# Decoder layer on eight cores: content scores in eight 64x32 tiles, cross scores on row halves, and a new order on every engine

## The chip, the cores and the metric

One Trainium2 chip; the kernel runs on 8 of its NeuronCores, one batch element on each, with no traffic between them. The metric is the device time of the slowest core in microseconds. TensorE does matmuls and transposes and writes PSUM; VectorE (DVE), ScalarE (ACT) and GpSimd (POOL) do the rest, and SyncE (SP) issues the DMAs. PSUM has eight banks of 128 x 512 f32.

## The reference

All in float32; each core has x of 256 tokens x 256 features and a context of 120 tokens.

```python
x = x + attn(layernorm(x))     # 16 heads of 16: softmax(Q K^T / 4 + Q rel_emb^T) V, then Wo
                               # rel_emb[i, j] = rel_table[clip(j - i + 128, 0, 256)]
x = x + xattn(layernorm(x), ctx)   # 16 heads, 120 keys; e / (1 + sum e), e = exp(s - max)
x = x + soft_moe(layernorm(x))     # below
# soft_moe: xn = rmsnorm(x) * gamma; sn = rmsnorm(slot_embeds) * slot_gamma   (8 experts x 128 slots)
# logits = xn . sn; dispatch = softmax over tokens; combine = softmax over the 1024 slots
# slots = dispatch^T xn; h = gelu(slots w1 + b1) (1024 wide); eo = h w2 + b2; out = combine eo
```

## The kernel before

Five engine programs are written out by hand; semaphores alone order them against each other, and each engine runs its own list in order. Where f32 accuracy is needed at speed, a tensor is kept as two rounded halves (`Halves`, hi and lo) and `split_matmul` (L108 to L112) makes three matmuls of them, one instruction each. A plain f32 matmul is two instructions.

**Self-attention scores.** A step g of 0 to 15 (`PAIRS`) takes two blocks of 8 query positions (s = 0, 1). For a block, 16 heads x 8 positions fill the 128 rows of the output and 256 keys its columns, so one step fills one bank. `scores(g)` (L1060) makes, for each s, the relative part with one `split_matmul` of the block's queries by position against a shifted window of the relative table (`rel`), and adds the content part with two plain matmuls in tiles of 128x64 (L1074): one for each chunk of 8 heads, with `q_by_head`, in which each head's 16 features are nonzero only in its own 8 columns. Score banks are 0 and 1 in turn, so step g waits for the exponentials of g - 2.

**A step's way on.** `maximum(g)` (DVE, L753), `exponentials(g)` (ACT, L516, two instructions with their sums), `inverse(g)` (DVE, L760), `normalise(g)` (POOL, L371), `transpose_prob(g)` (TensorE, L1098, four transposes), `copy_prob(g)` (DVE L771, or ACT L554 for the steps in `ACT_COPIES`), then `contexts` (L1125, tiles of 128x32). `prob` has four places (`ROWS`), so exponentials(g) waits for the transposes of g - 4. The transposes stand `LAG` = 2 steps behind their scores, between two scores. Between the steps lie: the second half of the queries by position (`mask_queries` on POOL, L1037, L483, L743), the values, the context's keys and values, and the slots' way: squares (ACT), roots (POOL L420), a scaling of `slot_emb` by its inverse norm and gamma (DVE, L827, eight instructions), transposes (L1153) and their split into halves (L585, L832).

**Cross-attention.** Steps 16 to 23 take 4 heads each: one plain matmul (L1077) of 128 rows, tile 128x128, against `k_by_head`, in which each of 8 heads is masked. 16 to 19 belong to token tile t = 0, 20 to 23 to t = 1. `contexts`, `projection` (L1143), `residual` and the next layer norm follow for each t.

**Routing and experts.** `col_logits`, softmax over columns and its halves, `fill_slots`, the row softmax and its transposes (`transpose_combine`), which `split_combine` (DVE L931, after ACT's L662) makes into halves. `outputs(e)` waits for `comb_ready` >= 1, so for split_combine(0). The experts then run `hidden(e)` (L1342) and `outputs(e - 1)` in turn, with `mix`. SP holds the loads of experts 2 to 4 until `s_psum` has 16 and `ctx_psum` 2.

## Time and profile before

| | |
|---|---|
| median of 3 runs | 181.4 us (181.34 to 182.11) |
| the profiled execution's own time | 181.07 us |
| its span, slowest core | 179.3 us (cores 176.8 to 179.3) |
| TensorE matmul busy | 168.2 us (94%) of 1420 instructions |
| DVE, ACT, POOL busy | 104.7, 105.5, 88.9 us |

The span runs from the first to the last instruction of the slowest core; about 1.8 us lie around it. Matmuls overlap in TensorE's pipeline, so the busy time of TensorE is not a sum of work: the distance between starts tells what an instruction costs. The granted clock is given in tenths of full speed or as a share of it.

### The profile page before, as it was taken

The numbers are of one execution on the slowest core, as the hardware profiler recorded it, in microseconds if no ns is written. First come the engines' busy times: TensorE is split into PE (matmuls) and PEld (weight loads), VectorE is DVE, ScalarE is ACT, GpSimd is POOL, SyncE is SP. The second block draws the span as 40 slices with busy tenths as digits, with TensorE's granted clock in tenths as the row PEclk, the third lists the DMA queues.
The fourth block names the chain that finished last, engine by engine and source line by source line (L and its number), as shares of the span: only waits on it lengthen the run. The fifth ranks groups of instructions, "written<-read, shape, count | busy, mean of one in ns | idle before, by whom it ended". The sixth has DMA issues, their size and how long they took to land.

```text
span 179.3 us, 3724 instructions; the slowest of 8 cores (176.8 to 179.3 us)
## 1 busy us (share of the span) xinstructions
PE 168.2 (94%) x1420; PEld 138.7 (77%) x1420; DVE 104.7 (58%) x228; ACT 105.5 (59%) x320; POOL 88.9 (50%) x79
## 2 busy tenths in 40 slices
PE   7869999999999999899799999997999999999993
PEld 7657666666676657564558999996999999999992
DVE  3395564737996874689855396905733424335253
ACT  2144747885343345778631398299896696787700
POOL 5184256356693744474713100794075664854900
PEclk9999999999999999999879999999999999999999
DMA  5999999300000000599998000000069999000001
GB/s 86 272 297 302 347 288 309 121 0 0 0 4 0 0 4 0 199 290 263 285 304 285 24 4 0 0 4 0 0 194 316 292 303 276 32 0 4 0 0 59
DMA packets 13841, 23.14 MB, mean 129 GB/s; under 512 B 768, under 2 KB 10752, under 8 KB 13696
## 3 DMA queue, kind: packets, MB, share of 16 engines
q1 hardware_dynamic: 13824, 22.91, 42.0%
q8 instruction: 11, 0.18, 0.4%
q14 instruction: 6, 0.05, 0.1%
HBM read 22.64 MB, written 0.26 MB: 128 GB/s over the span
## 4 chain that ended last, share of the span: by engine, by line
PE 62%; DVE 16%; ACT 10%; issue 4%; DMA 3%; POOL 2%; DVEq 1%; SPq 1%
PE banks L1342 12%; PE banks L110 9%; PE banks L1074 8%; PE banks L111 7%; PE banks L112 7%; DVE slot_emb L827 4%; PE banks L1098 3%; DMA rel_raw<-in_rel_window 3%; ACT prob L516 3%; DVE q_masked L718 2%; PE banks L1143 2%; DVE neg_max L753 2%; PE banks L1125 1%; PE banks L1077 1%; PE banks L1037 1%
## 5 line engine op out<-in xcount | busy, mean ns | idle before, releaser
L516 ACT ACTIVATE prob<-banks,neg_max 128x256 f32<-128x256 f32 (+1 forms) x64 | 26.0, 421 | 23.1 <-DVE neg_max L753 23.1
L371 POOL TENSOR_TENSOR prob<-prob,rsum 128x512 f32<-128x512 f32 (+2 forms) x24 | 24.8, 1035 | 26.4 <-DVE rsum L760 23.7
L942 DVE TENSOR_TENSOR hid_lo<-banks,hid_hi 128x512 fp32r<-128x512 f32 x16 | 11.1, 692 | 30.3 <-ACT hid_hi L673 30.2
L463 POOL TENSOR_TENSOR w_split_lo<-early_w,w_split_hi 128x2048 fp32r<-128x2048 f32 x4 | 19.1, 4792 | 17.5 <-DVE w_split_hi L936 12.6
L753 DVE TENSOR_REDUCE neg_max<-banks 128x2 f32<-128x512 f32 (+1 forms) x24 | 16.2, 673 | 17.1 <-PE banks L1074 15.2
L463 POOL TENSOR_TENSOR w_split_lo<-late_w,w_split_hi 128x2048 fp32r<-128x2048 f32 x4 | 18.4, 4591 | 15.0 <-ACT w_split_hi L678 15.0
L1074 PE MATMUL banks<-kt,q_by_head 128*64 128x256 f32 x128 | 20.9, 404 | 0.0
L110 PE MATMUL banks<-w_split_hi,hid_hi 128*128 128x256 f32 x64 | 18.7, 292 | 1.6 <-issue 1.6
L668 ACT ACTIVATE banks<-banks,lasting 128x128 f32<-128x128 f32 x64 | 17.8, 344 | 2.8 <-PE banks L1342 2.5
L112 PE MATMUL banks<-w_split_lo,hid_hi 128*128 128x256 f32 x64 | 18.1, 283 | 0.0
L111 PE MATMUL banks<-w_split_hi,hid_lo 128*128 128x256 f32 x64 | 18.1, 283 | 0.0
L1342 PE MATMUL banks<-inp,early_w 128*128 128x128 f32 x128 | 14.9, 275 | 0.0
L1342 PE MATMUL banks<-inp,late_w 128*128 128x128 f32 x128 | 14.9, 275 | 0.0
L1342 PEld LDWEIGHTS banks<-inp,late_w 128*128 128x128 f32 x128 | 14.6, 192 | 0.0
L1342 PEld LDWEIGHTS banks<-inp,early_w 128*128 128x128 f32 x128 | 14.6, 192 | 0.0
L771 DVE COPY prob_t<-banks 128x512 f32<-128x512 f32 (+1 forms) x21 | 14.1, 673 | 0.4 <-PE banks L1098 0.4
L110 PEld LDWEIGHTS banks<-w_split_hi,hid_hi 128*128 128x128 f32 x64 | 12.3, 192 | 1.8 <-issue 1.8
L516 ACT ACTIVATION_READ_ACCUMULATOR prob<-banks,neg_max 128x1 f32 x64 | 13.3, 208 | 0.0
L110 PE MATMUL banks<-rel_hi,q_by_pos_hi 128*128 128x256 f32 x32 | 12.2, 382 | 0.1
L111 PEld LDWEIGHTS banks<-w_split_hi,hid_lo 128*128 128x128 f32 x64 | 12.3, 192 | 0.0
L112 PEld LDWEIGHTS banks<-w_split_lo,hid_hi 128*128 128x128 f32 x64 | 12.2, 191 | 0.0
L110 PEld LDWEIGHTS banks<-rel_hi,q_by_pos_hi 128*128 128x128 f32 x32 | 6.0, 188 | 6.7 <-issue 6.4
(160 smaller groups left out, 392.0 us busy)
## 6 DMA issues: line engine op xcount, KB each, us to landing
early_w<-in_w SPq DMA_DIRECT2D x8, 1024.0 KB, 12.7
late_w<-in_w SPq DMA_DIRECT2D x8, 1024.0 KB, 14.2
slot_emb<-in_slot_embeds SPq DMA_DIRECT2D x1, 1024.0 KB, 14.5
b<-in_b SPq DMA_DIRECT2D x1, 1024.0 KB, 4.6
cross_kv<-in_cross_kv SPq DMA_DIRECT2D x1, 641.0 KB, 9.4
cross_q<-in_cross_q SPq DMA_DIRECT2D x1, 641.0 KB, 11.3
queries<-in_queries SPq DMA_DIRECT2D x1, 384.0 KB, 4.9
values<-in_values SPq DMA_DIRECT2D x1, 384.0 KB, 7.1
```

The lines of the kernel that those rows point to most:

```text
L110: nc.tensor.matmul(out, a.hi, b.hi, start=start, stop=False)
L111: nc.tensor.matmul(out, a.lo, b.hi, start=False, stop=False)
L112: return nc.tensor.matmul(out, a.hi, b.lo, start=False, stop=stop)
L371: nc.gpsimd.tensor_tensor(rows, rows, along(rsum[:, g % ROWS, own], "p (s a) -> p s a", (P, own.stop - own.start, size), a=1), ALU.mult).t ...
L463: nc.gpsimd.tensor_tensor(part.lo[:], w2_of(e), part[:].hi_value(), ALU.subtract).then_inc(w2_lo, 1)
L516: m = nc.scalar.activation(prob[:, r, s * size:(s + 1) * size], score_bank(g)[:, s * size:(s + 1) * size], ACT.Exp, bias=neg_max[:, r, s:s ...
L668: m = nc.scalar.activation(hidden[:, k, :], hidden[:, k, :], ACT.Gelu, bias=b1[:, e, n * HK // 2 + k:n * HK // 2 + k + 1])
L753: nc.vector.tensor_reduce(neg_max[:, g % ROWS, :groups], score_bank(g)[:, :groups * size].rearrange("p (s j) -> p s j", s=groups), AX.X, A ...
L771: nc.vector.tensor_copy(to, transposed).then_inc(pt_ready, 1)
L942: nc.vector.tensor_tensor(part.lo, hidden_bank(e, n), part.hi_value(), ALU.subtract).then_inc(h_lo, 1)
L1074: m = nc.tensor.matmul(bank[g % RING][rows, to], q_by_head[:, c, n].rearrange("p h i -> p (h i)"), kt[:, c, :], start=False, stop=True)
L1342: m = nc.tensor.matmul(bank[4 + (2 * e + n) % 4][:, k % 4 * P:(k % 4 + 1) * P], w1_of(e)[:, c, k * P:(k + 1) * P], inp[:, c, e * SLOTS:(e ...
```

## The change

- Two steps make a unit u (eight of them). `relative_scores` issues the two steps' split matmuls for one s in a row. `content_scores` then issues eight plain matmuls in tiles of 64x32: 64 features (4 heads) of contraction, 32 rows of output. `q_by_head` masks 4 heads instead of 8 (`quad_mask`). The two steps of a unit write two banks; the odd step takes its keys from `kt_swapped`, a copy of `kt` with its partition halves exchanged, so that a column group's two tiles stand in different row halves. Steps hold other blocks (`blocks_of`), and there are four score banks (0, 1, 6, 7): a unit waits for the exponentials of two units before.
- Queries are transposed twice (`queries_t`, with a shifted copy, `q_tok` wider by 64), for the row halves.
- Cross scores use rows of one half (64 features), tile 64x128; `k_by_head` masks 4 heads.
- Every engine's list is new: transposes two units behind their scores; the values' matmuls and more of the queries' work ahead of the first scores; nine probability copies on ACT instead of three (steps 1, 2, 3, 11, 13, 15, 19, 22, 23). ACT also rounds `rel` and masks a quarter of the first queries, POOL makes `rel.lo`.
- `slot_emb` is no longer scaled: slot gamma is applied per feature as the transposed slots are split, and the inverse norm per slot to the logits (`raw_max`, `col_max`, `copy_logits` in two instructions, a scale in `col_exponentials`).
- `split_combine(0)` is made wholly by DVE, ahead of `split_hidden(0)`; ACT rounds only the second tile.

The diff, cut to its core:

```diff
+UNITS = PAIRS // 2
+QUAD = 4
...
-ACT_COPIES = (PAIRS - 1, STEPS - 2, STEPS - 1)
+ACT_COPIES = (1, 2, 3, 11, 13, 15, 19, 22, 23)
...
-    q_by_head = first.sb("q_by_head", [P, C, NI, HC, QB])
+    q_by_head, kt_swapped = first.sb("q_by_head", [P, C, NI, QUAD, QB]), first.sb("kt_swapped", [P, C, S])
...
-    k_by_head, vz2 = second.sb("k_by_head", [P, C, HC, SK]), second.sb("vz2", [SK, 2, D])
+    k_by_head, vz2 = second.sb("k_by_head", [P, C, QUAD, SK]), second.sb("vz2", [SK, 2, D])
...
+    def blocks_of(g):
+
+        return 4 * (g // 2) + g % 2, 4 * (g // 2) + 2 + g % 2
...
-        return bank[{STEPS - 4: 5, STEPS - 3: 6, STEPS - 2: 7}.get(g, g % RING)]
+        return bank[(0, 1, 6, 7)[g % 4] if g < PAIRS else (1, 6, 7, 0)[g % 4]]
...
+            t, u, a = g // (PAIRS // T), g // 2 % (UNITS // T), g % 2
+            return (prob_t[:, t].rearrange("p k h (u s a i) -> p u a (k h) s i", s=2, a=2, i=QB)[:, u, a], from_.rearrange("p (x s i) -> p x s i", s=2, i=QB))
...
+            pool.wait_ge(rel_hi, 1)
+            nc.gpsimd.tensor_tensor(rel.lo[:], rel_raw[:], rel[:].hi_value(), ALU.subtract).then_inc(rel_lo, 1)
             pool.wait_ge(consts_in, DMA)
-            mask_queries(0, 2)
...
+            act.wait_ge(rel_in, DMA)
+            nc.scalar.copy(rel.hi[:], rel_raw[:]).then_inc(rel_hi, 1)
+            act.wait_ge(consts_in, DMA)
+            act.wait_ge(q_ready, 1)
+            for i in range(QB):
+                m = nc.scalar.activation(q_masked[:, 0, 4:8, i, :], q_tok[:, 0, 4 * HD:8 * HD].rearrange("p (h d) -> p h d", h=4), ACT.Copy, scale=mask[:, i:i + 1])
+            m.then_inc(masked_act, 1)
...
+                for c in range(C):
+                    m = nc.scalar.activation(kt2[:, c, :], bank[4][:, c * SK:(c + 1) * SK], ACT.Identity, bias=xbk[:, c:c + 1])
+                m.then_inc(k2_ready, 1)
 
...
+            exponentials(2)
+            exponentials(3)
+            copy_prob(1)
+            scale_gammas()
+            exponentials(4)
+            context_keys()
+            exponentials(5)
+            copy_prob(2)
...
+            exponentials(22)
+            copy_prob(19)
+            exponentials(23)
+            normalise_last()
+            copy_prob(22)
             copy_last_ctx(0)
-            copy_prob(STEPS - 1)
...
-                nc.scalar.copy(log[:, j, :], bank[j]).then_inc(log_ready, 1)
+                for s in range(2):
+                    m = nc.scalar.activation(log[:, j, s * S:(s + 1) * S], bank[j][:, s * S:(s + 1) * S], ACT.Copy, scale=slot_inv[:, 2 * j + s:2 * j + s + 1])
+                m.then_inc(log_ready, 1)
...
-                    for t in range(T):
-                        act.wait_ge(comb_psum, t + 1)
-                        nc.scalar.copy(comb_t.hi[:, t].rearrange("p e n -> p (e n)"), pair_of_banks(2 * t)).then_inc(comb_hi, 1)
+                    act.wait_ge(comb_psum, T)
+                    nc.scalar.copy(comb_t.hi[:, T - 1].rearrange("p e n -> p (e n)"), pair_of_banks(2)).then_inc(comb_hi, 1)
...
+            nc.vector.tensor_copy(kt_swapped[:P // 2], kt[P // 2:])
+            for c in range(C):
+                m = nc.vector.tensor_copy(kt_swapped[P // 2:, c], kt[:P // 2, 1 - c])
+            m.then_inc(k_swapped, 1)
...
-                for e in (2 * j, 2 * j + 1):
-                    nc.vector.scalar_tensor_tensor(slot_emb[:, e, :], slot_emb[:, e, :], slot_inv[:, e:e + 1], slot_gamma, ALU.mult, ALU.mult).then_inc(slot_scaled, 1)
...
-                nc.vector.tensor_reduce(col_max[:, j, :], bank[j].rearrange("p (s n) -> p s n", s=2), AX.X, ALU.max, negate=True).then_inc(col_max_ready, 1)
+                nc.vector.tensor_reduce(raw_max[:, j, :], bank[j].rearrange("p (s n) -> p s n", s=2), AX.X, ALU.max, negate=True).then_inc(raw_max_ready, 1)
+                dve.wait_ge(raw_max_ready, j + 1)
+                nc.vector.tensor_tensor(col_max[:, j, :], raw_max[:, j, :], slot_inv[:, 2 * j:2 * j + 2], ALU.mult).then_inc(col_max_ready, 1)
...
+                    nc.vector.tensor_copy(to.hi, pair_of_banks(0)).then_inc(comb_hi_dve, 1)
+                    dve.wait_ge(comb_hi_dve, 1)
...
+            split_combine(0)
             split_hidden(0)
-            split_combine(0)
             split_combine(1)
...
+            def relative_scores(u, s):
+
+                for g in (2 * u, 2 * u + 1):
+                    n = blocks_of(g)[s]
+                    w = S - QB - n * QB
+                    split_matmul(nc, score_bank(g)[:, s * S:(s + 1) * S], q_by_pos[:, n].rearrange("p h i -> p (h i)"), rel[:, w:w + S], True, False)
+
+            def content_scores(u, s):
+
+                for c in range(C):
+                    for half in range(2):
+                        for g, keys in ((2 * u, kt), (2 * u + 1, kt_swapped)):
+                            n, place = blocks_of(g)[s], (2 * c + half - g % 2) % 4
+                            chunk, features = place // 2, slice(place % 2 * P // 2, (place % 2 + 1) * P // 2)
+                            rows = slice((2 * c + half) * 32, (2 * c + half + 1) * 32)
+                            m = nc.tensor.matmul(score_bank(g)[rows, s * S:(s + 1) * S], q_by_head[features, chunk, n].rearrange("p h i -> p (h i)"), keys[features, chunk, :],
+                                                 start=False, stop=True, tile_position=(features.start, rows.start))
+                            if s == 1 and c == C - 1 and half == 1:
+                                m.then_inc(s_psum, 1)
+
+            def first_unit_scores(s):
...
+            def unit_scores(u, s):
+
+                if u >= 2 and s == 0:
+                    pe.wait_ge(exp_ready, 2 * u - 2)
+                if u == UNITS // T and s == 0:
+                    pe.wait_ge(qp_lo, 8)
+                    pe.wait_ge(head_act, QUAD)
+                if u == UNITS // T // 2 and s == 0:
+                    pe.wait_ge(head_dve, C)
+                relative_scores(u, s)
+                content_scores(u, s)
+
...
+                t, c, q = tile(g - PAIRS)
+                rows = slice(q * P // 2, (q + 1) * P // 2)
+                m = nc.tensor.matmul(score_bank(g)[:, 0:GH * SK], qt2[rows, c, t * P:(t + 1) * P], k_by_head[rows, c], start=True, stop=True,
+                                     tile_position=(rows.start, 0))
...
+            unit_scores(3, 0)
+            transpose_prob(2)
+            transpose_prob(3)
+            unit_scores(3, 1)
+            transpose_prob(4)
+            unit_scores(4, 0)
+            transpose_slots(0)
+            unit_scores(4, 1)
+            transpose_prob(5)
+            unit_scores(5, 0)
+            transpose_prob(6)
+            transpose_prob(7)
+            context_values()
+            unit_scores(5, 1)
+            contexts(0, 0, 0)
+            contexts(0, 0, 1)
+            unit_scores(6, 0)
+            transpose_slots(1)
...
+            transpose_prob(10)
+            transpose_prob(11)
+            pe.wait_ge(out_in, DMA)
+            projection(0, 0)
+            transpose_prob(12)
+            transpose_slots(2)
+            transpose_prob(13)
+            contexts(0, 1, 0, 0, 2)
+            contexts(0, 1, 1, 0, 2)
+            transpose_prob(14)
+            normed_t(0)
+            transpose_slots(3)
+            transpose_prob(15)
             pe.wait_ge(xq_in, DMA)
-
-            pe.wait_ge(slot_lo, EP)
             queries2(0)
-            transpose_prob(14)
-            transpose_prob(15)
...
```

## Rows read from the trace of the kernel before

**Rows 1.** The page: its span line.

```profile
span 179.3 us, 3724 instructions; the slowest of 8 cores (176.8 to 179.3 us)
```

**Rows 2.** Stretches: busy us (x instructions) per engine, PEclk, DMA share, GB/s.

```profile
15.80:43.20 27.40, 27.38 (x181) 17.67 (x182) 14.65 (x35) 18.58 (x65) 13.54 (x13) 1.00 0.63 196
43.20:54.80 11.60, 11.60 (x130) 7.68 (x129) 11.44 (x21) 4.47 (x16) 7.85 (x10) 1.00 0.01 1
...
79.50:95.00 15.50, 13.36 (x110) 8.22 (x109) 11.21 (x32) 9.29 (x48) 7.31 (x12) 0.89 0.98 283
...
125.80:176.20 50.40, 50.40 (x431) 50.19 (x432) 20.98 (x41) 34.36 (x74) 27.55 (x6) 1.00 0.41 126
```

**Rows 3.** The chain of waits: start us, us, what.

```profile
8.07 0.43 DVE rel_hi L705
...
9.65 3.64 DVE q_masked L718 x3
...
15.82 0.36 PE banks L110
...
50.30 3.32 DVE slot_emb L827 x4
...
70.97 0.81 PE banks L1077 x2
...
84.59 1.38 ACT prob L516 x7
...
88.20 1.99 PE banks L1143 x4
...
94.33 0.70 PE banks L1143 x2
...
98.70 0.44 PE banks L1002 x2
...
124.18 1.61 issue
```

**Rows 4.** Timeline of TensorE in the self-attention stage: start us, us, instruction.

```profile
25.78 0.37 PE L110 MATMUL banks<-rel_hi,q_by_pos_hi 128*128 128x256 f32 x1
...
26.10 0.28 PE L112 MATMUL banks<-rel_lo,q_by_pos_hi 128*128 128x256 f32 x1
26.30 0.65 PE L1074 MATMUL banks<-kt,q_by_head 128*64 128x256 f32 x4
26.89 0.39 PE L110 MATMUL banks<-rel_hi,q_by_pos_hi 128*128 128x256 f32 x1
...
28.02 0.66 PE L1098 MATMUL banks<-consts,prob 128*128 128x128 f32 x4
28.51 0.60 PE L1037 MATMUL banks<-consts,q_masked 128*128 128x128 f32 x4
```

**Rows 5.** Timeline of TensorE at the first contexts.

```profile
49.99 1.95 PE L1125 MATMUL banks<-prob_t,vz 128*32 128x128 f32 x64
51.88 0.39 PE L110 MATMUL banks<-rel_hi,q_by_pos_hi 128*128 128x256 f32 x1
```

**Rows 6.** Groups by form: busy us, mean ns | idle before, by whom ended.

```profile
L753 DVE TENSOR_REDUCE neg_max<-banks 128x2 f32<-128x512 f32 x16 | 11.0, 687 | 15.2 <-PE banks L1074 15.2
L771 DVE COPY prob_t<-banks 128x512 f32<-128x512 f32 x15 | 10.1, 673 | 0.4 <-PE banks L1098 0.4
...
L760 DVE RECIPROCAL rsum<-sums 128x2 f32<-128x2 f32 x16 | 2.5, 154 | 1.0 <-ACT prob L516 1.0
...
L931 DVE TENSOR_TENSOR comb_t_lo<-banks,comb_t_hi 128x1024 fp32r<-128x1024 f32 x2 | 2.4, 1219 | 0.3 <-ACT comb_t_hi L662 0.3
...
L516 ACT ACTIVATE prob<-banks,neg_max 128x256 f32<-128x256 f32 x32 | 14.9, 469 | 23.1 <-DVE neg_max L753 23.1
...
L619 ACT COPY log<-banks 128x512 f32<-128x512 f32 x4 | 2.3, 598 | 0.0
...
L371 POOL TENSOR_TENSOR prob<-prob,rsum 128x512 f32<-128x512 f32 x16 | 17.3, 1084 | 23.8 <-DVE rsum L760 23.7
```

More of the change, by code:

```diff
@@ new lines, in normalise_last @@
+            def normalise_last():
+                act.wait_ge(rsum_ready, STEPS)
+                r = (STEPS - 1) % ROWS
+                for s in range(GH // 2):
+                    rows = prob[:, r, s * SK:(s + 1) * SK]
+                    m = nc.scalar.activation(rows, rows, ACT.Copy, scale=rsum[:, r, s:s + 1])
+                m.then_inc(norm_ready_act, 1)
+            queries_t(1)
+            act.wait_ge(qt_ready, T)
+            queries_by_head(0)
+            queries_by_position(1, 0)
@@ new lines, in _ @@
+            slot_squares(0)
+            slot_squares(1)
+            exponentials(6)
+            exponentials(7)
+            round_slots(0)
+            slot_squares(2)
+            slot_squares(3)
+            slot_squares(4)
+            exponentials(8)
+            exponentials(9)
+            slot_squares(5)
+            slot_squares(6)
+            slot_squares(7)
+            exponentials(10)
+            exponentials(11)
+            copy_ctx()
+            round_slots(1)
+            exponentials(12)
@@ new lines, in _ @@
+            maximum(0)
+            maximum(1)
+            queries_by_position(1, 2)
+            inverse(0)
+            inverse(1)
+            queries_by_position(1, 3)
+            maximum(2)
+            copy_prob(0)
+            maximum(3)
+            inverse(2)
+            inverse(3)
+            maximum(4)
+            maximum(5)
+            inverse(4)
+            inverse(5)
+            maximum(6)
+            maximum(7)
+            copy_prob(4)
+            inverse(6)
+            inverse(7)
@@ new lines, in _ @@
+            split_slots(0)
+            maximum(8)
+            copy_prob(5)
+            maximum(9)
+            copy_prob(6)
+            copy_prob(7)
+            inverse(8)
+            inverse(9)
+            context_values()
+            maximum(10)
+            maximum(11)
+            invert_slots()
+            inverse(10)
+            inverse(11)
+            split_slots(1)
+            maximum(12)
+            maximum(13)
+            copy_prob(8)
+            inverse(12)
+            copy_prob(9)
@@ L865, in _ @@
+            inverse(13)
+            maximum(14)
+            copy_prob(10)
+            maximum(15)
+            inverse(14)
+            residual(0, 0)
+            statistics(1, 0)
+            copy_prob(12)
+            inverse(15)
+            layer_norm(xn2, 1, 0).then_inc(xn_ready, 1)
+            split_slots(2)
             copy_prob(14)
+            copy_xt2(0)
+            split_slots(3)
+            copy_ctx(0, 1)
             maximum(16)
-            copy_ctx(0, 1)
             maximum(17)
-            inverse(16)
@@ L1003, in transpose_tile, with queries_t @@
                 return m
+            def queries_t(t):
+                transpose_tile(bank[2 * t], q_tok, t)
+                for c in range(C):
+                    m = nc.tensor.transpose(bank[2 * t][:, D + c * P:D + (c + 1) * P], q_tok[:, t, c * P + P // 2:(c + 1) * P + P // 2], ident)
+                m.then_inc(qt_psum, 1)
             def by_token(to, w, t):
@@ L1018, in _ @@
             pe.wait_ge(q_ready, 1)
[L1019 removed]
+            queries_t(0)
             def keys(o):
@@ new lines, in _ @@
+            pe.wait_ge(v_in, DMA)
+            pe.wait_ge(q_ready, 2)
+            for t in range(T):
+                m = by_token(bank[3][:, t * D:(t + 1) * D], wv, t)
+            m.then_inc(v_psum, 1)
+            pe.wait_ge(q_ready, 2)
+            pe.wait_ge(k_ready, 1)
+            queries_t(1)
+            queries_by_position(1, 0)
+            queries_by_position(1, 1)
+            first_unit_scores(0)
+            first_unit_scores(1)
+            queries_by_position(1, 2)
+            unit_scores(1, 0)
```

513 lines of the change are left out of this document (252 added, 261 removed).

## The prediction

> **What bounds the kernel now.** I read the page first: the span is 179.3 us [rows 1]. Then the table by stretches, which shows that no one engine bounds all of it. From the first scores to 43.2 us TensorE is busy throughout while DVE has work for 14.65 of 27.40 us; from 43.2 to 54.8 DVE has work for 11.44 of 11.60 us; in the cross-attention's second half nobody is full and TensorE's clock is down to 0.89; in the experts TensorE is full again, 50.40 of 50.40 us [rows 2]. The chain of waits says the same in order of time: TensorE from 15.82 on, then DVE with the slots' scaling (the last four of eight in 3.32 us), then TensorE up to the first cross scores at 70.97, a slow projection at 88.20, the third layer norm's last transposes at 98.70, and 1.61 us of waiting ahead of `outputs(0)` [rows 3]. DVE and ACT otherwise wait for others in this stage: ACT's exponentials stood idle 23.1 us for the maxima, the maxima 15.2 us for the content scores, POOL 23.8 us for the sums [rows 6]. So a microsecond of scores taken from TensorE there is worth one, as long as the other three keep pace.
>
> **Price of the content scores.** Let x be one f32 instruction of 256 columns and y what a change of tile shape costs. Four L1074 instructions on two tiles start at 26.30 and the next shape starts at 26.89 [rows 4]: 2x + y = 0.59. The first contexts are 64 instructions of 128 columns (x/2 each) on four tiles, 49.99 to 51.88 [rows 5]: 8x + y = 1.89. Hence x = 0.217 and y = 0.16, and tiles of different column groups do run side by side. One s of a step now takes 25.78 to 26.30, 0.52, for the split matmul and 0.59 for content, 1.11 in all [rows 4]; two steps 2.22. After, one s of a unit is six relative instructions, 0.52 + 3 x 0.12 = 0.88, and 16 content instructions on eight tiles. No row shows a matmul on a row half, so this is bounded from both sides: all eight at once, 2x + y = 0.59; the halves in turn with only the column groups together, 4x + y = 1.03. I take 0.59, as four of four tiles overlapped fully in the nearest row. So 1.47 against 2.22, and 16 of these: 12.0 us off TensorE (5.0 at the other bound). The weights stay hidden behind the moving columns in both.
>
> The Trainium skill (TensorE: Matmul & The Clock Gate, Packing small matmuls) gives a group of tiles one matmul's time and about 4 ns for each tile more; by it eight tiles cost some 0.03 us more a pass, an estimate of 0.06 x 16 = 1 us over the stage. No run here shows it yet.
>
> **The stage up to the first cross scores.** Ahead of the scores DVE loses the two `rel` instructions that began at 8.07 and held the queries until its first mask at 9.65, and a third of its masks (3.64 us for three) [rows 3]; ACT and POOL take them. The masks start about 0.9 sooner and end at about 11.1, so the values' matmuls (8x = 1.74) can start at about 12.7, an estimate from the lists. From there TensorE's work is: scores 16 x 1.47 = 23.5; transposes of 16 steps at 28.51 - 28.02 = 0.49, 7.8 [rows 4]; values 1.74; nine groups of four other transposes (slots, queries) at 2x, 3.9; context keys and values 8 and 4 instructions, 0.87 each; projection(0, 0) 4x = 0.87; queries2(0) 8 x 0.11 = 0.87; normed_t 0.22; contexts 1.89 and, in two parts of 64 columns, 2 x (4x + y) = 2.06. Sum 44.6, ending at 57.3 if nothing waits.
>
> Do the others keep up? Per step DVE spends about 0.6 on the maximum, 0.6 on a copy and 0.1 on the inverse (their rows say 0.69, 0.67 and 0.15, of which 0.08 overlaps the next); ACT about 0.93 on the exponentials (two of 0.47); POOL 1.08 [rows 6]. DVE: 16 maxima 9.8, ten copies 6.2, inverses 1.6, and about 11 for halves of queries and slots, values, masks and the norm: 29. It loses eight slot scalings of 0.83, 6.6 us, and the stall from 43.2 with them. ACT: 16 x 0.93 and six copies, squares, slots, queries: about 32. POOL 17.3 and about 11. All three lie below 45. The loop through the four `prob` places (exponentials 0.93, inverse 0.15, normalising 1.08, transposes 0.49, copy 0.6) is 3.3 us for four steps, and TensorE spends about 8 on them. So TensorE stays the bound, with waits at both ends: before the second unit (DVE is late with the queries' halves, as `kt_swapped` stands ahead of them) and at the last, where the scores of steps 14 and 15 still need maximum, exponentials, normalising, transposes, a copy and contexts, about 6.5 us, over which TensorE has some 6 us of other work. I allow 1.5 us. The first cross scores then start at 58.8 instead of 70.97: **-12.1**. SP's loads of experts 2 to 4 hang on the same semaphores and move up with it; they are needed only after 125 us.
>
> **Cross-attention, 70.97 to 98.70.** A cross score is two instructions of 480 columns, 0.81 [rows 3]. Two in a row on different row halves cost 0.81 + y together if halves overlap, nearly 1.8 if not. The contexts of t = 1 now lie ahead of step 16, and are counted above. Through projection, norm and queries2 I get about 9.0 us to the end of scores(20), now about 10: -1.0. Then ACT is the chain, 1.38 us a step [rows 3]; a copy (0.59) is put between exponentials 22 and 23: +0.6. Behind exponentials(23) come now 11.7 us, among them the projection at the low clock (1.99 for 4x = 0.87) ahead of transposes that could have gone first. After, transposes(22) go first and DVE copies less: inverse 0.5, half the normalising on ACT 0.7, transposes 0.49, copy 0.6, contexts 0.59, copy 0.3, and 94.33 to 98.70, 4.4 us, as before, are 7.6; I take 9.1, halfway down and for the clock: -2.6. Together **-3.0** (0 to -4.5).
>
> **Routing.** The slots' norms now cost four small DVE instructions (0.15 each, about 0.2 with the wait; one on the chain) and ACT copies of logits in two pieces of 0.47, overlapping by 0.09, for one of 0.60 [rows 6]: up to 0.25 more, and two of them in the chain. **+0.7** (0.3 to 1.2).
>
> **Experts.** `outputs(0)` waits for split_combine(0), which stands behind both split_hidden and ACT's two roundings; that is the 1.61 us [rows 3]. DVE now rounds and splits (two of 1.2 [rows 6]) while ACT loads its table and runs the first gelus, so `outputs(0)` waits for split_hidden alone, which ends where the 1.61 begin. TensorE is full from there to the end [rows 2], so all of it arrives: **-1.6**.
>
> Sum: -12.1 - 3.0 + 0.7 - 1.6 = -16.0 on the profiled execution's 181.07, 165.1; the median of the runs shown is 0.3 above it, so **165.4 us**. Less than 0.5% either way, 0.9 us, is what measurements of this kernel could not tell from nothing.
>
> **Rivals.**
> - *Row halves take turns.* 0.44 us more in each of 16: +7.0, of which about 1 is hidden at the start, and +0.5 in the cross scores: 172. Against it: four column tiles overlap without loss [rows 5]; for it: no row has a row half. 0.13.
> - *The lists wait on each other.* With TensorE thinner, ACT is full for 32 of 45 us, in strict order, with copies, squares and slots between exponentials; if half of the units lose 1 us, +4 to +5: 170. For it: ACT and DVE now go on waiting at each step [rows 6]. 0.18.
> - *A bank takes only one row half at a time* (ends slower). A step's bank is written by both halves, in column groups in turn. Were the two halves kept out of one bank, only two of eight tiles would go together: 8x + y = 1.89 for one s, +1.30 x 16 = +20.8: 186. It decides from 1.6 us for one s on, 0.59 + 16.0 / 16. Nothing in the trace speaks on it. 0.05. The Trainium skill (TensorEngine Tiling (Array Packing), Restrictions and Gotchas) says that different row tiles cannot access the same PSUM bank at once; taken by the whole bank, that is this rival, and taken by a bank's 32 rows the change keeps to it.
> - *The clock falls.* It was granted in full while TensorE was busy, and 0.89 where it was busy 13.36 of 15.50 us [rows 2]. If gaps bring that into the self-attention, a tenth of 45 us and a little more: +5, 170. 0.06, and slower than before only if it stays near half for 16 us: 0.01.
>
> Forecast 0.57. Its own range is 162.5 to 168.5. Faster by over 0.5% 0.93, within 0.5% 0.01, slower 0.06. The range takes in the halves' bound above and a full gain in cross-attention below: 161.5 to 173.
>
> **What would show it.** Content scores of one s of a unit in about 0.6 us from first start to the next shape (1.0 or 1.9 in the rivals); first cross scores near 58 to 60; no L827; DVE below 30 us of work before them; maxima waiting for TensorE and not TensorE for `prob`; the exponentials(23) to the last transposes in about 9 us; no wait of 1.6 us ahead of `outputs(0)`; experts as long as before. A first content score later than 17.5, or transposes that stand waiting for POOL in mid-stage, would make the forecast too low.

## The result: 172.3 us where 165.4 was forecast, and the profile after

The changed kernel takes 172.27 us, the median of four runs (170.88 to 173.33), against 181.37 (180.49 to 182.11) in the same rounds. The ratio is 0.950, 95% interval 0.945 to 0.955: 9.1 us less, where 16.0 were forecast. The time lies in the whole range (161.5 to 173) but outside the 162.5 to 168.5 of the case named "forecast", which was held the likeliest. The mechanism on which that case rests, eight tiles at once, is there; of its four terms only the combine's came as forecast.

The first fence is the page's span line and its clock row; the rows below it answer to [rows 1].

```profile
span 169.1 us, 4011 instructions; the slowest of 8 cores (166.6 to 169.1 us)
...
PEclk9999999999999998796999999999999999999999
```

The clock row has a dip (8, 7, 9, 6) that lies in the cross-attention. The table by stretches answers to [rows 2]: first the self-attention, its end, the cross-attention in five pieces (65.50:81.00 lies across three of them), then the experts.

```profile
18.70:51.30 32.60, 32.57 (x480) 23.61 (x481) 21.23 (x54) 23.73 (x89) 18.93 (x22) 1.00 0.44 139
51.30:60.40 9.10, 8.05 (x176) 6.98 (x174) 7.52 (x17) 5.79 (x18) 4.21 (x5) 1.00 0.01 3
60.45:66.00 5.55, 3.50 (x14) 1.40 (x14) 4.63 (x13) 3.82 (x24) 1.73 (x3) 1.00 0.60 176
66.00:69.00 3.00, 2.87 (x16) 2.71 (x16) 1.91 (x6) 2.15 (x13) 1.98 (x5) 0.62 0.92 288
69.00:75.00 6.00, 4.54 (x34) 2.01 (x32) 4.51 (x13) 3.52 (x22) 3.24 (x5) 0.91 0.96 273
75.00:81.00 6.00, 4.82 (x33) 3.38 (x33) 2.73 (x9) 4.08 (x19) 3.07 (x7) 0.72 0.94 303
...
65.50:81.00 15.50, 12.46 (x83) 8.10 (x81) 9.65 (x28) 10.26 (x57) 8.79 (x16) 0.78 0.94 292
...
81.00:88.74 7.74, 6.92 (x73) 5.38 (x72) 5.01 (x19) 1.80 (x5) 2.13 (x3) 1.00 0.81 270
115.60:166.00 50.40, 50.40 (x431) 50.19 (x432) 21.17 (x41) 34.88 (x77) 27.49 (x6) 1.00 0.42 126
```

In the self-attention TensorE is busy 32.57 of 32.60 us, while DVE, full before from 43.2 to 54.8 [rows 2], has 21.23 us of work in 32.60. In the cross-attention TensorE is first partly idle (3.50 us of work in 5.55) and then at 0.62 and 0.72 of its clock; over 15.5 us that is 0.78, where the 15.5 us of before had 0.89. Before, the clock fell there on one core of the eight, the profiled one; in the changed kernel it fell on seven. In the experts it is full as before.

The timeline of TensorE gives the price of the content scores, as [rows 4] did. Two row groups and four column groups make eight tiles, so `L1224` begins eight times at once.

```profile
29.33 0.36 PE L112 MATMUL banks<-rel_hi,q_by_pos_hi 128*128 128x256 f32 x1
...
30.21 0.40 PE L1224 MATMUL banks<-kt,q_by_head 64*32 64x256 f32 x1
30.21 0.40 PE L1224 MATMUL banks<-kt_swapped,q_by_head 64*32 64x256 f32 x1
...
30.25 0.40 PE L1224 MATMUL banks<-kt_swapped,q_by_head 64*32 64x256 f32 x1
30.45 0.38 PE L1224 MATMUL banks<-kt,q_by_head 64*32 64x256 f32 x1
...
30.80 1.09 PE L1283 MATMUL banks<-consts,prob 128*128 128x128 f32 x8
```

Eight instructions start between 30.21 and 30.25, the next eight from 30.45 on, and the next shape at 30.80: 0.59 us for sixteen instructions of one s of a unit, and 1.47 from the first relative instruction (29.33). Both are the forecast's numbers to the hundredth.

The chain of waits (start us, us, what) runs through the three places where the sum missed: the start of the scores, the cross-attention and the routing.

```profile
7.79 1.15 PE banks L1150 x4
...
9.04 0.42 DVE q_tok L807
...
9.70 1.76 DVE q_masked L816
...
16.66 0.63 DVE kt_swapped L848
...
17.30 1.27 DVE kt_swapped L850 x2
...
18.70 0.67 PE banks L1224 x16
...
60.45 1.06 PE banks L1261 x4
...
74.05 0.98 POOL prob L388
75.03 0.17 POOL den L394
...
75.30 0.16 DVE den L871
...
75.79 0.99 POOL prob L388
...
88.74 0.44 PE banks L1138 x2
...
92.31 1.20 ACT col_prob L714 x4
...
114.85 0.70 DVE hid_lo L1078
115.59 0.38 PE banks L112
```

Set against [rows 3], the stretches account for the whole difference of the two profiled executions, 10.2 us (181.07 to 170.88). That of the changed kernel was its fastest; its median lies 1.4 us higher, and e4 below, the changed kernel once more, has in its profiled execution a cross-attention longer by 1.1.

| stretch | before | after | change | forecast |
|---|---|---|---|---|
| to the first cross scores | 70.97 | 60.45 | -10.5 | -12.1 |
| cross-attention, to the last transposes | 27.7 | 28.3 | +0.6 | -3.0 |
| from there to `outputs(0)` (125.80, 115.59) | 27.1 | 26.85 | -0.25 | +0.7 - 1.6 |
| experts, to the end | 53.5 | 53.5 | 0 | 0 |

### The profile page after: what moved, and what is told of

Read it like the earlier page. It is cut to its first block, busy times and chain, and to the rows that moved or that the text cites. A ratio compares the mean times of both kernels' runs of the same rounds, so it can differ in the third digit from the quotient of the medians.

```text
span 169.1 us, 4011 instructions; the slowest of 8 cores (166.6 to 169.1 us)
## 1 busy us (share of the span) xinstructions
PE 155.2 (92%) x1552; PEld 134.0 (79%) x1552; DVE 98.3 (58%) x225; ACT 109.6 (65%) x340; POOL 85.1 (50%) x76
## 4 chain that ended last, share of the span: by engine, by line
PE 63%; DVE 12%; ACT 12%; DMA 3%; issue 3%; POOL 3%; DVEq 1%; SPq 1%
PE banks L1548 13%; PE banks L112 8%; PE banks L113 8%; PE banks L114 8%; PE banks L1224 6%; PE banks L1283 4%; PE banks L1312 3%; DMA queries<-in_queries 3%; PE banks L1286 2%; ACT col_prob L714 2%; PE banks L1261 2%; POOL prob L388 2%; DVE neg_max L860 2%; PE banks L1365 2%; ACT log L720 2%
## 5 line engine op out<-in xcount | busy, mean ns | idle before, releaser
L388 POOL TENSOR_TENSOR prob<-prob,rsum 128x512 f32<-128x512 f32 (+2 forms) x24 | 24.1, 1009 | 21.4 <-DVE rsum L867 14.7
L565 ACT ACTIVATE prob<-banks,neg_max 128x256 f32<-128x256 f32 (+1 forms) x64 | 26.2, 435 | 6.5 <-DVE neg_max L860 6.0
L1078 DVE TENSOR_TENSOR hid_lo<-banks,hid_hi 128x512 fp32r<-128x512 f32 x16 | 11.1, 692 | 24.7 <-ACT hid_hi L774 24.7
L499 POOL TENSOR_TENSOR w_split_lo<-late_w,w_split_hi 128x2048 fp32r<-128x2048 f32 x4 | 18.3, 4582 | 13.2 <-ACT w_split_hi L779 13.2
L860 DVE TENSOR_REDUCE neg_max<-banks 128x2 f32<-128x512 f32 (+1 forms) x24 | 15.6, 671 | 4.0 <-PE banks L1224 2.6
L565 ACT ACTIVATION_READ_ACCUMULATOR prob<-banks,neg_max 128x1 f32 x64 | 14.3, 223 | 0.0
L1224 PE MATMUL banks<-kt,q_by_head 64*32 64x256 f32 x128 | 10.5, 388 | 0.6 <-DVE kt_swapped L850 0.6
L878 DVE COPY prob_t<-banks 128x512 f32<-128x512 f32 (+1 forms) x15 | 10.1, 682 | 0.8 <-PE banks L1286 0.4
L1224 PE MATMUL banks<-kt_swapped,q_by_head 64*32 64x256 f32 x128 | 10.5, 388 | 0.0
L112 PE MATMUL banks<-rel_hi,q_by_pos_hi 128*128 128x256 f32 x32 | 10.5, 328 | 0.0
## 6 DMA issues: line engine op xcount, KB each, us to landing
cross_q<-in_cross_q SPq DMA_DIRECT2D x1, 641.0 KB, 11.1
```

What stands on the lines that cost most here:

```text
L112: nc.tensor.matmul(out, a.hi, b.hi, start=start, stop=False)
L388: nc.gpsimd.tensor_tensor(rows, rows, along(rsum[:, g % ROWS, own], "p (s a) -> p s a", (P, own.stop - own.start, size), a=1), ALU.mult).t ...
L499: nc.gpsimd.tensor_tensor(part.lo[:], w2_of(e), part[:].hi_value(), ALU.subtract).then_inc(w2_lo, 1)
L565: m = nc.scalar.activation(prob[:, r, s * size:(s + 1) * size], score_bank(g)[:, s * size:(s + 1) * size], ACT.Exp, bias=neg_max[:, r, s:s ...
L860: nc.vector.tensor_reduce(neg_max[:, g % ROWS, :groups], score_bank(g)[:, :groups * size].rearrange("p (s j) -> p s j", s=groups), AX.X, A ...
L878: nc.vector.tensor_copy(to, transposed).then_inc(pt_ready, 1)
```

## The experiments

Each kernel was timed beside the kernel before, so ratios to it are compared; 0.01 of a ratio is 1.8 us.

**The content scores on two tiles (e1) and with one relative product in three (e2).** Theory A: TensorE bounds the stage, so what its content scores cost arrives in full.

```
-                for c in range(C):
-                    for half in range(2):
-                        for g, keys in ((2 * u, kt), (2 * u + 1, kt_swapped)):
+                for g in (2 * u, 2 * u + 1):
+                    for c in range(C):
+                        rows = slice(c * P // 2, (c + 1) * P // 2)
+                        m = nc.tensor.matmul(score_bank(g)[rows, ...], q_by_head[:, c, n:n + 2]..., kt[:, c, :], ...)
```

> The changed kernel with its new order, but the content scores on two tiles of 128x64 for one step after the other, eight instructions for one s of a unit on two tiles instead of sixteen on eight (operands of the right size, two blocks of a step's queries taken at once, so the scores are not the reference's). By the derived costs one s then takes 4x + y = 1.03 us instead of 0.59, 0.44 more. Theory A (TensorE bounds the self-attention in the changed kernel): nearly all of 16 x 0.44 = 7.0 us arrives, 6 to 7 us slower than the changed kernel, about 178.5. Theory B (the lists of ACT and DVE bound it): under 3 us arrives, 173 to 175.

Measured: 179.5 us (178.34 to 179.88), ratio 0.988 (0.984 to 0.992). The chain shows what one s of a unit now costs.

```profile
29.98 1.01 PE banks L1222 x8
30.99 0.59 PE banks L1290 x4
```

1.01 against 0.59, so 0.42 more in each of 16, 6.7 us; the stretch from the first content score to the last grew from 32.0 to 38.8 us, and the median by 6.9 over the changed kernel's own repetition (e4). The eight tiles alone are worth that, and all of it arrives: theory A holds for the changed kernel.

```
-                    split_matmul(nc, score_bank(g)[:, ...], q_by_pos..., rel[:, w:w + S], True, False)
+                    nc.tensor.matmul(score_bank(g)[:, ...], q.hi, r.hi, start=True, stop=False)
```

> The changed kernel with the relative part of the self-attention's scores as one matmul of the high halves instead of three (the low halves' products are left out). One s of a unit loses four instructions of 0.12 us, 0.48, 7.7 us over sixteen. Theory A (TensorE bounds the stage, the others have about 8 us of slack in 32): 4 to 7 us faster than the changed kernel, about 166. Theory B (the lists bind already): under 2 us faster, 170 to 172.

Measured: 169.56 us (169.3 to 169.81), ratio 0.934 (0.931 to 0.937). Of 16 x 0.48 = 7.7 us taken from TensorE, 3.7 arrived inside the stage (32.0 to 28.3) and 3.0 in the time, less than theory A's 4 to 7 and more than theory B's 2. The table by stretches has the reason:

```profile
19.90:48.20 28.30, 25.11 (x413) 16.18 (x418) 19.53 (x50) 22.85 (x86) 17.71 (x20) 1.00 0.48 147
```

TensorE now stands idle for 3.2 us, with ACT at 22.85 of 28.30. So the changed kernel is bound by TensorE, and some 4 us below it the rival "the lists wait on each other" begins.

**The clock in the cross-attention (e3, e4, e5, e6).** Theory C: gaps in TensorE's work let the clock fall there. Theory D: the order of VectorE's list makes the gaps, and that order is the loss. e3 puts plain matmuls on a matrix of zeros into the gaps, e5 moves the layer norm ahead of an inverse and its copy ahead of a maximum, e6 has the edits of e3 and e5, and e4 is the changed kernel once more.

```
             scores(19)
+            keep_warm(7, bank[4][:, P:])
...
             transpose_prob(19)
+            keep_warm(7, bank[4][:, P:])
             transpose_prob(20)
+            keep_warm(4, bank[4][:, P:])
             transpose_prob(21)
```

> The changed kernel with idle matmuls on zeros put into three gaps of TensorE in the cross-attention (7 behind scores 19, 7 ahead of the transposes of 20, 4 ahead of those of 21; 0.21 us each, into columns of bank 4 that nobody reads). Theory C (the cross-attention got no faster since its gaps lower the clock: queries2 takes 1.65 instead of 0.86, transposes 0.90 and 1.03 instead of 0.45): the clock stays at 1.0 from 66 to 81 us and 1.5 to 3 us are won. Theory D (the order of DVE and ACT binds there and the clock costs nothing on the chain): no change, or slower by what the fillers delay, up to 1 us.

> The changed kernel once more, unchanged, on the chip of the other runs, as their base: 171 to 173 us.

```
             maximum(18)
-            inverse(16)
             layer_norm(xn2, 1, 1).then_inc(xn_ready, 1)
-            maximum(19)
+            inverse(16)
             copy_xt2(1)
+            maximum(19)
```

> The changed kernel with two exchanges in DVE's list of the cross-attention: the second tile's layer norm ahead of the inverse of step 16, and its copy to SBUF ahead of maximum 19. In the changed kernel the inverse waited for POOL's constants and ran 64.53 to 64.94, while the norm's scale was there at 64.68. Theory D (DVE's order holds the cross-attention): 0.5 to 1 us faster than the changed kernel, 171.8. Theory C (the clock holds it): the same within 0.3 us.

> The exchanges of the run before together with the idle matmuls in three gaps. The idle matmuls alone gave 1.8 us. Both theories together: 1.8 + 0.5, 170.3; if the fillers now delay the norm's transposes (they end at about the same moment), 170.8 as without the exchanges.

| | median us | ratio (95%) | cross-attention us |
|---|---|---|---|
| e4, unchanged | 172.61 | 0.951 (0.948 to 0.955) | 29.4 |
| e3, plain matmuls | 170.83 | 0.940 (0.936 to 0.943) | 26.5 |
| e5, norm first | 173.39 | 0.954 (0.948 to 0.960) | 29.8 |
| e6, both | 170.16 | 0.942 (0.937 to 0.946) | 26.9 |

The last column runs from the first cross score to the last transposes in each one's profiled execution. Two rows by stretches (66 to 69 and 75 to 81 us), first of e4, then of e3:

```profile
66.00:69.00 3.00, 2.60 (x12) 2.36 (x13) 2.28 (x5) 2.84 (x18) 2.65 (x5) 0.58 0.98 251
...
75.00:81.00 6.00, 4.17 (x30) 3.09 (x31) 2.89 (x10) 4.01 (x22) 3.63 (x7) 0.65 0.96 282
```

```profile
66.00:69.00 3.00, 2.58 (x22) 2.15 (x21) 2.70 (x9) 3.00 (x20) 2.33 (x5) 1.00 0.99 314
...
75.00:81.00 6.00, 5.27 (x54) 4.08 (x55) 3.16 (x10) 4.69 (x25) 3.99 (x7) 1.00 0.97 292
```

With the plain matmuls the clock is 1.00 there on all eight cores, and the time falls by 0.012 of the ratio, 2.1 us. The changed kernel's own cores say the same without an added instruction: in its profiled execution core 7 alone kept the clock at 1.00, and from its first cross score to its first column logits are 27.5 us, on the seven others 29.0 to 29.7. The order alone brings nothing (e5 against e4), nor on top of the clock (e6 against e3): C holds, and D falls for this order. But 26.5 us is still not the 24.7 of the forecast. Part of what is left is the pace of POOL's normalising, 1.74 us from step to step in the chain above (74.05, 75.79) and the same at full clock in e3:

```profile
74.96 0.99 POOL prob L388
...
76.72 0.99 POOL prob L388
```

Between two of them lie POOL's `den`, queued behind the normalising, and DVE's sum and inverse, which need it. The forecast had ACT as the chain there, at 1.38 a step [rows 3] and a copy of 0.6 between the last two: 4.7 us for three steps. In e3 the normalising of step 23 begins at 80.22, so three steps take 5.3. That is 0.5 of the 1.8 us; the other 1.3 were not taken apart. That `den` could go ahead of the normalising on POOL was not tried.

**Early combine, put into the kernel before (e7).** DVE rounds and splits the first combine weights, and does so ahead of `split_hidden(0)`.

```
-                    for t in range(T):
-                        act.wait_ge(comb_psum, t + 1)
-                        nc.scalar.copy(comb_t.hi[:, t]..., pair_of_banks(2 * t)).then_inc(comb_hi, 1)
+                    act.wait_ge(comb_psum, T)
+                    nc.scalar.copy(comb_t.hi[:, T - 1]..., pair_of_banks(2)).then_inc(comb_hi, 1)
...
+                if t == 0:
+                    nc.vector.tensor_copy(to.hi, pair_of_banks(0)).then_inc(comb_hi_dve, 1)
...
+            split_combine(0)
             split_hidden(0)
-            split_combine(0)
```

> The kernel before with one part of the change alone: split_combine(0) made wholly by DVE and ahead of split_hidden(0), ACT rounds the second tile only. The prediction prices it at 1.6 us, as TensorE is full behind outputs(0): 180.2 against 181.8. Rival: another wait (the weights' low halves from POOL, or ACT's gelus) takes its place, under 0.5 us.

Measured: 179.98 us, ratio 0.994 (0.991 to 0.997), 1.05 us less; in its trace the column logits' first matmul and the first of `outputs(0)` are 24.7 us apart instead of 26.2, 1.5 less. The wait of 1.61 us is gone, as in the changed kernel, where `outputs(0)` follows `hid_lo` at once (114.85, 115.59).

**The slots' scaling cut short in the kernel before (e8).** Before, DVE was full from 43.2 to 54.8 us and stood in the chain with its scalings. Each is cut from 256 columns to 8.

```
-  nc.vector.scalar_tensor_tensor(slot_emb[:, e, :], slot_emb[:, e, :], slot_inv[:, e:e + 1], slot_gamma, ...)
+  nc.vector.scalar_tensor_tensor(slot_emb[:, e, :8], slot_emb[:, e, :8], slot_inv[:, e:e + 1], slot_gamma[:, :8], ...)
```

> The kernel before with the slots' scaling on DVE cut to 8 of 256 columns an instruction (the slots' values are then not scaled, so the output differs). It takes some 5.5 of the 6.6 us of the eight instructions off DVE. The chain runs over them from 44.4 to 53.6, with TensorE's scores stalled beside them. If the change's gain in the self-attention were mostly this stall, 4 to 5 us faster, 177. If TensorE's own work is what counts there too, 2 to 3 us, 179.

Measured: 180.6 us, ratio 0.997 (0.994 to 1.0005), at most 1.1 us and perhaps nothing. The groups by form, of the kernel before and then of e8, show that the edit took off less than was expected:

```profile
L827 DVE SCALAR_TENSOR_TENSOR slot_emb<-slot_emb,slot_inv,lasting 128x256 f32<-128x256 f32 x8 | 6.9, 907 | 0.1
```

```profile
L827 DVE SCALAR_TENSOR_TENSOR slot_emb<-slot_emb,slot_inv,lasting 128x8 f32<-128x8 f32 x8 | 5.1, 683 | 0.1
```

So 1.8 us of DVE's work went, not 5.5. In e8 the chain runs through TensorE alone from 42 to 60 us, and the stretch from the first content score to the last is 49.9 us on each of the eight cores, where it was 50.4 to 50.5. The chain had shown DVE, yet TensorE's own list was nearly as long: 1.8 us off DVE bought 0.5 in the stage. What all 6.6 us of scaling cost in the kernel before, or would cost in the changed kernel, whose TensorE list is 12 us shorter, was not measured.

**The keys' swapped copy on two engines (e9).** In the changed kernel the first content score waits 0.60 us for `kt_swapped`.

```
+            act.wait_ge(k_ready, 1)
+            for c in range(C):
+                m = nc.scalar.copy(kt_swapped[P // 2:, c], kt[:P // 2, 1 - c])
+            m.then_inc(k_swapped, 1)
```

> The changed kernel with one move: the lower half of kt_swapped is made on ScalarE (two copies of 64 partitions by 256) while VectorE makes the upper one, instead of all three pieces on VectorE one after the other (0.63 and 2 x 0.63 us in the trace, ending at 18.56). Theory E: the late start is passed on by a stage that TensorE bounds, so the first content score, which waited for kt_swapped until 18.70, comes about 1.2 us earlier and the cross scores and the end come earlier by the same: about 171 us against 172.3, ratio 0.943. Rival F: the queries, which landed late in the trace, hold the first unit anyway, or VectorE's list sets the stage's pace, and the end moves by less than 0.3 us.

Measured: 172.58 us (171.87 to 173.5), ratio 0.953 (0.950 to 0.956), against e4's 0.951: no gain that the time shows. By that number it was rival F. The cores tell more. In four of them the clock stayed at 1.00 at the start; these ended at 167.5 to 168.0 us, and their first content score came at 17.65 on average, against 18.3 over the eight cores of the changed kernel, all of which had 1.00 there. The other four made the queries' product at half clock for part or all of it; they ended at 169.6 to 170.7, and the slowest core is the time. In the tables by stretches, cores 7 and 0 of these four, then core 4 of the others:

```profile
8.00:10.00 2.00, 1.88 (x5) 1.53 (x6) 0.00 (x0) 0.55 (x2) 0.00 (x0) 0.50 0.92 288
...
8.00:10.00 2.00, 2.00 (x6) 1.56 (x5) 0.34 (x1) 0.61 (x1) 0.81 (x1) 0.50 0.94 259
```

```profile
8.00:10.00 2.00, 1.37 (x6) 1.24 (x7) 0.12 (x1) 0.61 (x1) 0.08 (x1) 1.00 0.95 281
```

So neither theory as written: the start moved by 0.6, not 1.2, and the cores that lost their clock at the start are the last ones. That is not e9's own doing: in the profiled executions of e3 and e10, whose starts are the changed kernel's, it fell on three cores each, in those of the changed kernel and of e4 on none.

**Routing without the slots' inverse (e10).**

```
-    bias=col_max[:, j, s:s + 1], scale=slot_inv[:, 2 * j + s:2 * j + s + 1], accum_out=...)
+    bias=col_max[:, j, s:s + 1], accum_out=...)
...
-    for s in range(2):
-        m = nc.scalar.activation(log[:, j, s * S:(s + 1) * S], ..., ACT.Copy, scale=slot_inv[...])
+    nc.scalar.copy(log[:, j, :], bank[j]).then_inc(log_ready, 1)
```

> The changed kernel without the slots' inverse in the routing: the column maxima, the copy of the logits and the exponential read the logits as they are (one instruction each, the exponential with a constant scale), so the slots' logits stay unscaled there and the output is another; the amount of other work is that of the changed kernel. The prediction charged these parts 0.7 us. Theory G: they cost about 1.3 us, since an exponential with a scale per partition takes 0.56 to 0.62 us against 0.47, three times and more in a row on the chain, and the column maxima have one more operation of 0.17: column logits to the first output's split in about 24.7 us instead of 26.0, end about 171.0. Rival H, the prediction's 0.7: 25.3 us and an end of 171.6.

Measured: 171.43 us (170.86 to 171.9), ratio 0.944 (0.941 to 0.947), 0.007 or 1.3 us below e4; first column logits to first `outputs(0)` 24.6 us instead of 26.0. The time alone, whose two intervals almost touch, would not rule out H's 0.7. The traces do: from the first column logits to the first product with the combine weights are 35.3 to 35.4 us on the eight cores of the changed kernel and 34.0 to 34.1 on those of e10. Theory G holds. The groups by form, of the changed kernel and then of e10:

```profile
L714 ACT ACTIVATE col_prob<-banks,col_max,slot_inv 128x256 f32<-128x256 f32 x8 | 4.5, 581 | 2.4 <-DVE col_max L1039 2.4
```

```profile
L714 ACT ACTIVATE col_prob<-banks,col_max 128x256 f32<-128x256 f32 x8 | 3.7, 475 | 2.2 <-DVE col_max L1035 2.2
```

An exponential whose scale is a value per partition took 581 ns against 475. The forecast had counted the copies and not this.

**Three moves together (e11), and a fourth at the start (e12).** e11 has e9's edit, e3's, and in the routing ACT's copy of the dispatch logits ahead of that of the last column logits.

> The changed kernel with the three moves together that the runs point to: kt_swapped made on two engines, the plain matmuls that keep TensorE's clock at 1.00 through the cross-attention (worth 1.8 us by themselves), and in the routing the copy of the dispatch logits ahead of that of the column logits on ScalarE, with VectorE's rounding of the weights moved behind them. If the gains add up: -1.2, -1.8 and up to -0.5, so 168.7 us, ratio 0.930, at most 169.5. If the start is not passed on, 170.3.

Measured: 170.5 us (169.55 to 170.84), ratio 0.939 (0.936 to 0.942), the weaker of the two cases: the start was not passed on. Six cores ended between 165.1 and 166.1 us, two at 167.7 and 168.8. The late one, core 5, and below it core 1 (busy us as in [rows 2]):

```profile
4.00:8.00 4.00, 1.76 (x12) 1.09 (x11) 1.50 (x5) 0.75 (x2) 1.17 (x2) 0.91 0.81 189
8.00:13.00 5.00, 4.81 (x13) 3.94 (x14) 2.52 (x4) 2.58 (x10) 2.79 (x2) 0.50 0.99 310
```

```profile
4.00:8.00 4.00, 2.92 (x16) 2.21 (x16) 1.50 (x5) 0.74 (x2) 0.99 (x2) 1.00 0.92 215
8.00:13.00 5.00, 4.62 (x29) 3.67 (x28) 4.51 (x7) 3.74 (x14) 3.98 (x4) 1.00 0.98 297
```

On core 5 TensorE works 1.76 of 4.00 us, the queries' product starts at 8.19 (7.14 on core 1), and the clock is then at 0.50 for five. It gets 13 matmuls done where core 1 gets 29. e12 puts six plain matmuls into that stretch.

```
+            keep_warm(2, bank[6])
             for t in range(T):
                 pe.wait_ge(xn_ready, t + 1)
                 transpose_tile(bank[2 * t], xn, t).then_inc(xt_psum, 1)
+                keep_warm(1 + 2 * t, bank[6])
             pe.wait_ge(q_in, DMA)
```

> The kernel with three moves (kt_swapped on two engines, the routing's copies reordered, plain matmuls in the cross-attention) and a fourth: six plain 128x128 matmuls at the start, two ahead of the transposes of xn, one between and three behind them, ahead of the wait for the queries. In the kernel without them two of the eight cores show a granted clock of 0.50 from 8 to 11 us and longer, and end at 167.7 and 168.8 us, while the other six end between 165.1 and 166.1. Theory J: TensorE has little to do between 5 and 8 us, where the queries land late the clock falls just before the values' first products, and the time, that of the slowest core, comes from there; with the plain matmuls all eight cores hold 1.00 from 8 us, the early cores lose up to 0.4 us, and the time is 168.6 us, ratio 0.929. Rival K: the clock there falls on the chip's account whatever TensorE does, or the late queries alone make those cores late: no core or few change, 170.4 us, ratio 0.938.

Measured: 168.81 us (168.27 to 169.3), ratio 0.929 (0.9265 to 0.9314). All eight cores have 1.00 from 7 to 11 us and end between 165.2 and 166.5; core 5:

```profile
4.00:8.00 4.00, 3.58 (x25) 3.01 (x24) 1.50 (x5) 0.74 (x2) 1.06 (x2) 1.00 0.90 226
8.00:13.00 5.00, 4.83 (x26) 3.81 (x27) 3.73 (x5) 3.54 (x13) 3.40 (x3) 1.00 0.98 287
```

Theory J holds in its main part: with more work for TensorE ahead of the queries the clock stays, and the time follows. Its "where the queries land late" does not hold. In e9 core 0's product starts at 7.6 us, early, and the clock is at 0.50; core 4's starts at 8.6, the latest of all, at 1.00. Between 4 and 8 us TensorE had worked 2.35 us on core 0 and 2.63 on core 4. And lateness alone costs little: the latest cores of e12, 1 and 6 with 8.3 us, end at 166.5 and 166.0.

This version beats both kernels: 13.0 us below the kernel before, and by the ratios (0.929 against 0.951) 4.1 below the changed one. What e9's edit and the routing's reordering are worth in it was not measured.

## Why the prediction was right on the scores and 6.9 us too low

Of the 6.9 us, 5.8 lie between the sum (165.1) and the profiled execution (170.88) and are taken apart here.

**Content scores: right.** 0.59 for one s of a unit, 1.47 with the relative part, both measured. From the start of the values' matmuls the forecast counts 44.6 us of TensorE's work and 1.5 of waits; the trace has 14.17 (values) to 60.45 (first cross scores), 46.3 against 46.1. TensorE is the bound (e1), and the allowance for waits was right too (0.60 at `kt_swapped`, and 1.05 idle between 51.3 and 60.4).

**The start: wrong, 1.5 us.** The step that failed is "The masks start about 0.9 sooner and end at about 11.1, so the values' matmuls can start at about 12.7". They began at 14.17, and the first content score came at 18.70, past the 17.5 that the prediction gave as a sign of being too low. Its reading of the two `rel` instructions was sound. In the timeline of the kernel before, the queries' product starts early, and DVE takes it up only behind them:

```profile
7.04 1.99 PE L1007 MATMUL banks<-queries,xt 128*128 128x256 f32 x8 [0.45 <-ACT xt L472]
...
9.13 0.42 DVE L710 TENSOR_TENSOR q_tok<-banks,queries 128x256 f32<-128x256 f32 x1
```

That is 2.09 us from product to `q_tok`; in the changed kernel it is 1.25 (7.79, 9.04). Three things took the gain away on the profiled core. Its product itself started 0.75 later, as the load of the queries landed later; on the three cores where it started at 7.1 to 7.2 the first mask came at 9.05 to 9.12, 0.6 sooner than before. The new shifted copy of `q_tok` costs 0.1 ahead of the masks (9.04 to 9.70, where it was 9.13 to 9.65). And two masks took 3.22 us where three took 3.64; on the eight cores they took 2.38 to 3.25, so two thirds of 3.64 was their best case. ACT and POOL masked and rounded beside them; what stretched the masks was not separated. On every core the values' matmuls began later than forecast, at 13.0 to 14.3.

**Cross-attention: wrong, 3.6 us, and the largest miss.** Forecast -3.0 with a bound of 0; measured +0.6, and in e4's profiled execution +1.7 (29.4 against 27.7). The step that failed is "I take 9.1, halfway down and for the clock", and with it the -1.0 ahead of it. By ACT's timeline the exponentials of step 20 begin at 81.46 before and 71.48 after, and those of 23 end at 87.43 and 77.93. So the part up to step 20 grew by 0.5 where -1.0 was forecast, the exponentials grew by 0.5 where +0.6 was, and the part behind them shrank by 0.5 where -2.6 was: 10.8 us, not 9.1. The forecast knew the clock only as the 0.89 of before [rows 2]. With the scores quicker, TensorE is busy 3.50 of the stage's first 5.55 us and then runs at 0.62 and 0.72. The timeline, first of the changed kernel, then of e3 at full clock, has the price for `queries2(1)` and four transposes:

```profile
66.62 1.81 PE L1365 MATMUL banks<-xt,cross_q 128*128 128x128 f32 x8
68.22 1.11 PE L1286 MATMUL banks<-consts,prob 128*120 128x128 f32 x4
```

```profile
68.40 1.06 PE L1365 MATMUL banks<-xt,cross_q 128*128 128x128 f32 x8
70.01 0.65 PE L1286 MATMUL banks<-consts,prob 128*120 128x128 f32 x4 [0.55 <-POOL prob L388]
```

e3 gives that back (26.5 us). What is then left to the forecast is in part POOL's and DVE's loop of 1.75 a step, which the forecast did not look at.

**Routing: half the size.** Forecast +0.7 (0.3 to 1.2), measured +1.3 (e10, and 26.0 in the changed kernel against 24.7 in e7). The step that failed is its count for this stage, small DVE instructions and copies of logits: it left out the scale of the exponentials, 0.11 us on each of eight. The 0.17 of `col_max` was in it.

**Combine: right.** Forecast -1.6; -1.5 in the trace of e7, -1.05 (0.5 to 1.6) by its ratio. **Experts: right**, 53.5 us in both.

**The rivals.** Row halves in turn would cost 1.03 for one s of a unit, and two row halves kept out of one bank 1.89; the trace has 0.59, so both are out. The Trainium skill (TensorEngine Tiling (Array Packing), Restrictions and Gotchas) bars different row tiles from one PSUM bank at once. Here the eight instructions at 30.21 to 30.25 write one pair of banks, both row halves into each bank but into different groups of 32 partitions, without delay, so for this layout the rule by whole banks does not hold. The Trainium skill's 4 ns for each tile more (TensorE: Matmul & The Clock Gate, Packing small matmuls) is of the size of the stagger of the starts, 0.04 us over eight; the sixteen instructions as a whole were not longer than 0.59. "The lists wait on each other" is not in the changed kernel (TensorE idle 0.03 of 32.60 us) but appears in e2. "The clock falls" did come, in the cross-attention and not in the self-attention, where I had put it. That place was not among the rivals. 172 us is also what "row halves take turns" would have given; the time alone would have pointed to the wrong cause.

## What to carry to other kernels

When a change makes one stage shorter, look at the next stage's granted clock at the gaps that the change leaves, not at the clock it had before: a few plain matmuls put into such gaps gave 2.1 us here in the cross-attention. When the time is that of the slowest of several cores, compare the cores before the instructions: e9's edit let the cores that kept their clock start 0.6 us sooner, and the time did not show it, as the other four had lost theirs. When a wait seems not to have gone away, read on all cores when its inputs came: here the removed 0.8 us was hidden on the profiled core by a load that landed 0.75 us later. And before counting work removed from an engine in the chain as time won, look whether another engine's list is just as long (e8).

## What the runs showed of the hardware that I had not expected

- Eight tiles of 64 x 32 run wholly side by side in f32: 16 instructions of 256 columns in 0.59 us, as long as 4 instructions on two tiles of 128 x 64.
- An exponential with a scale per partition took 581 ns for 128 x 256, with a constant one 475.
- A copy of 64 partitions x 512 columns on DVE took 627 ns in the changed kernel, and in e9 625 on core 1 and 935 on core 7, with the same shapes; two of 64 x 256 took 1.27 together on DVE and 403 ns each on ACT. What made the 935 was not separated.
- A multiply on DVE (`slot_emb`, with a scale per partition) cut from 256 columns to 8 still took 683 ns on the mean of the profiled core, against 907 (e8).
- TensorE's clock at the start differs between the cores of one execution: in e9 four of eight were at 1.00, and four fell to 0.50 for about 3 us and ended 2 to 3 us later. The queries' product started between 6.7 and 8.6 us there, and the latest of these cores kept 1.00.
